# Expert rows of a mixture layer: scatter-add into the output against a stored row buffer that is gathered and added in SBUF

### What is the reference?

```python
x = x + attention_stack(layernorm(x))            # 8 layers, not touched
x = x + cross_attention(layernorm(x), ctx_512)   # not touched
h = layernorm(x).reshape(-1, 256)                # 2048 tokens
shared_out = swiglu(h, shared_gate, shared_up, shared_down)
logits = h @ gate_w.T                            # 8 experts
top_id = argmax(logits, axis=-1)
xs = h * sigmoid(max(logits, axis=-1))[:, None]
for e in range(8):
    xe = where((top_id == e)[:, None], xs, 0.0)
    routed_out += swiglu(xe, r_gate[e], r_up[e], r_down[e])
x = x + (shared_out + routed_out).reshape(16, 128, 256)
```

### Which lines change?

The routed result is no longer added in HBM. Each tile's result goes by a plain DMA, still issued by GpSimd, into a second buffer rows_out, laid out as rows_in. A new stage combine follows the experts: 16 indirect DMAs gather the rows of each sequence's tokens from rows_out into SBUF by the same ROW, VectorE adds them to X in four pieces (the first two pieces wait for the first eight gathers, the other two for the last eight), and the four stores of out, which stood in route, come behind these adds. The token numbers, with their 16 columns, their iotas and their load, are dropped, so that rows_in has 256 columns in place of 272.

```diff
-ROW_W = D + 16
...
         self.SGU = sb("SGU", [P, 2, KD, FF])
         self.SD = sb("SD", [P, FC, D])
         self.GT = sb("GT", [P, KD, E])
-        self.ZERO = sb("ZERO", [P, ROW_W])
-        self.rows_in = nc.dram_tensor("rows_in", (ROWS, ROW_W), F32, kind="Internal").ap()
-        self.shared_in, self.routed_in, self.zero_set, self.zeroed, self.shared_out = (
-            ctx.enter_context(nc.semaphore(n)) for n in ("shared_in", "routed_in", "zero_set", "zeroed", "shared_out"))
+        self.ZERO = sb("ZERO", [P, D])
+        self.rows_in = nc.dram_tensor("rows_in", (ROWS, D), F32, kind="Internal").ap()
+        self.rows_out = nc.dram_tensor("rows_out", (ROWS, D), F32, kind="Internal").ap()
+        self.shared_in, self.routed_in, self.zero_set, self.zeroed = (
+            ctx.enter_context(nc.semaphore(n)) for n in ("shared_in", "routed_in", "zero_set", "zeroed"))
...
-            nc.gpsimd.memset(ffn.ZERO[:, :], 0.0).then_inc(set0, 1)
-            pool.wait_ge(set0, 1)
-
-            nc.gpsimd.iota(ffn.ZERO[:, D:D + 1].bitcast(I32), pattern=[[0, 1]], base=SEQS * P, channel_multiplier=0
-                           ).then_inc(ffn.zero_set, 1)
+            nc.gpsimd.memset(ffn.ZERO[:, :], 0.0).then_inc(ffn.zero_set, 1)
             nc.gpsimd.memset(HALF[:, :], -0.5).then_inc(set0, 1)
             nc.gpsimd.memset(MASK[:, :, :], 1.0).then_inc(set0, 1)
             nc.gpsimd.memset(V1[:, :, :, XK:XK + 1], 1.0).then_inc(ones_set, 1)
-            pool.wait_ge(set0, 3)
...
-        route(nc, X, ident, ffn, EID, ROW, PSX, out)
-        experts(nc, ident, ffn, EID, PSX, out)
-
-
-def route(nc, X, ident, ffn, EID, ROW, PSX, out):
+        route(nc, X, ident, ffn, EID, ROW, PSX)
+        experts(nc, ident, ffn, EID, PSX)
+        combine(nc, X, ffn.rows_out, ROW, out)
+
...
-        ZN = sb("ZN", [P, SEQS, ROW_W])
+        ZN = sb("ZN", [P, SEQS, D])
...
-        @block.sync
-        def _(sp):
-            for q in range(TILES):
-                sp.wait_ge(upd, q + 1)
-                sp.dma_start(out[q * TS:(q + 1) * TS, :, :].rearrange("b s d -> s b d"), X[:, q * TS:(q + 1) * TS, :]
-                             ).then_inc(ffn.shared_out, 16)
...
-            nc.gpsimd.iota(ZN[:, :, D:ROW_W].bitcast(I32), pattern=[[P, SEQS], [0, ROW_W - D]], base=0, channel_multiplier=1
-                           ).then_inc(token, 1)
-
             pool.wait_ge(sc, 1)
             pool.wait_ge(zt_mm, TILES)
             for b in range(SEQS):
-                ins = nc.gpsimd.tensor_tensor(ZN[:, b, 0:D], ZN[:, b, 0:D], SC[:, b:b + 1].to_broadcast([P, D]), ALU.mult)
+                ins = nc.gpsimd.tensor_tensor(ZN[:, b, :], ZN[:, b, :], SC[:, b:b + 1].to_broadcast([P, D]), ALU.mult)
             ins.then_inc(xs, 1)
             pool.wait_ge(xs, 1)
-            pool.wait_ge(token, 1)
             pool.wait_ge(row, 1)
             pool.wait_ge(ffn.zeroed, 16)
             for b in range(SEQS):
...
-                    ins = nc.vector.tensor_scalar(ZN[:, b, 0:D], X[:, b, :], MV[:, b, 0:1], RSTD[:, b:b + 1], ALU.subtract,
+                    ins = nc.vector.tensor_scalar(ZN[:, b, :], X[:, b, :], MV[:, b, 0:1], RSTD[:, b:b + 1], ALU.subtract,
...
-        TOKEN = sb("TOKEN", [P, RT])
-        token_in = sem("token_in")
...
-                sp.dma_start(XU[:, j, :], ffn.rows_in[bass.ds(u * P, P), 0:D]).then_inc(xu_in[j], 16)
+                sp.dma_start(XU[:, j, :], ffn.rows_in[bass.ds(u * P, P), :]).then_inc(xu_in[j], 16)
 
             for j in range(2):
                 load(0, j)
-            sp.dma_start(TOKEN[:, :], ffn.rows_in[:, D].rearrange("(u p) -> p u", p=P), allow_slow_non_contiguous=True
-                         ).then_inc(token_in, 16)
             with sp.Fori(1, PAIRS, 1) as i:
                 for j in range(2):
                     load(i, j)
@@ -1567,15 +1549,15 @@
 
         @block.gpsimd
         def _(pool):
-            tokens = out.rearrange("b s d -> (b s) d")
-            pool.wait_ge(token_in, 16)
-            pool.wait_ge(ffn.shared_out, 16 * TILES)
-            for u in range(RT):
+            def store(i, j):
+                u = 2 * i + j
                 pool.wait_ge(ou, u + 1)
-
-                pool.indirect_dma_start(out=tokens, out_offset=bass.IndirectOffsetOnAxis(TOKEN[:, u:u + 1].bitcast(U32), 0),
-                                        in_=OU[:, u % 2, :], in_offset=None, bounds_check=SEQS * P - 1, oob_is_err=False,
-                                        compute_op=ALU.add).then_inc(stored[u % 2], 16)
+                pool.dma_start(ffn.rows_out[bass.ds(u * P, P), :], OU[:, j, :]).then_inc(stored[j], 16)
+
+            with pool.Fori(0, PAIRS, 1) as i:
+                for j in range(2):
+                    store(i, j)
+            store(PAIRS, 0)
             pool.wait_ge(stored[0], 16 * (PAIRS + 1))
             pool.wait_ge(stored[1], 16 * PAIRS)
...
+def combine(nc, X, rows_out, ROW, out):
+    with ExitStack() as ctx:
+        def sem(name):
+            return ctx.enter_context(nc.semaphore(name))
+
+        RO = ctx.enter_context(nc.sbuf_tensor("RO", [P, SEQS, D], F32))
+        ro_in = [sem(f"ro_in{h}") for h in range(2)]
+        ready, written = sem("ready"), sem("written")
+        block = ctx.enter_context(nc.Block())
+
+        @block.sync
+        def _(sp):
+            for t in range(TILES):
+                sp.wait_ge(ready, t + 1)
+                sp.dma_start(out[t * TS:(t + 1) * TS, :, :].rearrange("b s d -> s b d"),
+                             X[:, t * TS:(t + 1) * TS, :]).then_inc(written, 16)
+            sp.wait_ge(written, 16 * TILES)
+
+        @block.gpsimd
+        def _(pool):
+            for b in range(SEQS):
+                pool.indirect_dma_start(out=RO[:, b, :], out_offset=None, in_=rows_out[:, :],
+                                        in_offset=bass.IndirectOffsetOnAxis(ROW[:, b:b + 1], 0)
+                                        ).then_inc(ro_in[b // (SEQS // 2)], 16)
+
+        @block.vector
+        def _(dve):
+            for t in range(TILES):
+                bs = slice(t * TS, (t + 1) * TS)
+                dve.wait_ge(ro_in[t // 2], 16 * SEQS // 2)
+                nc.vector.tensor_tensor(X[:, bs, :], X[:, bs, :], RO[:, bs, :], ALU.add).then_inc(ready, 1)
```

More of the change, by code:

```diff
@@ L961, in _ @@
             nc.gpsimd.memset(V1[:, :, :, XK:XK + 1], 1.0).then_inc(ones_set, 1)
-            pool.wait_ge(set0, 3)
+            pool.wait_ge(set0, 2)
             nc.gpsimd.affine_select(out=MASK[:, :, :], in_=MASK[:, :, :], compare_op=ALU.is_ge, fill=0.0, base=0,
@@ L1261, in mixture, with route @@
         PSX = ctx.enter_context(nc.psum_tensor("PSX", [P, 8, 512], F32))
-        route(nc, X, ident, ffn, EID, ROW, PSX, out)
-        experts(nc, ident, ffn, EID, PSX, out)
-def route(nc, X, ident, ffn, EID, ROW, PSX, out):
+        route(nc, X, ident, ffn, EID, ROW, PSX)
+        experts(nc, ident, ffn, EID, PSX)
+        combine(nc, X, ffn.rows_out, ROW, out)
+def route(nc, X, ident, ffn, EID, ROW, PSX):
     with ExitStack() as ctx:
@@ L1305, in route @@
         SGU, SD, GT = ffn.SGU, ffn.SD, ffn.GT
-        consts, before_set, v0, r0, xs, scattered, token = (
-            sem(n) for n in ("rconsts", "before_set", "rv0", "rr0", "rxs", "scattered", "rtoken"))
+        consts, before_set, v0, r0, xs, scattered = (
+            sem(n) for n in ("rconsts", "before_set", "rv0", "rr0", "rxs", "scattered"))
         zt_mm, lg_mm, pre_mm, g_mm, u_mm, o_mm = (
@@ L1523, in _, with experts @@
             added(TILES - 1)
-def experts(nc, ident, ffn, EID, PSX, out):
+def experts(nc, ident, ffn, EID, PSX):
     with ExitStack() as ctx:
```

### What does the profiler show before the change?

One profiled execution on the slowest core, in us unless ns is written; L12 is line 12 of the kernel. 1 busy time (PEld: TensorE's weight loads), 2 busy tenths in 40 slices (PEclk: granted clock), 3 DMA queues, 4 the chain that ended last, 5 costly groups with the idle time before them and its releaser, 6 DMA issues. The chain is left out here.

```text
span 3093.4 us, 37714 instructions
## 1 busy us (share of the span) xinstructions
PE 2884.1 (93%) x12878; PEld 2312.9 (75%) x12879; DVE 2398.8 (78%) x3522; ACT 1817.2 (59%) x2732; POOL 893.5 (29%) x576
## 2 busy tenths in 40 slices
PE   5799999999999999999999999999999985997999
PEld 4587888788878887888788878887888874775555
DVE  7779888888888888888888888888888835773111
ACT  4566666666666666666666666666666632442122
POOL 5004231423143314331433143314331124332212
PEclk9899999999999999999999999999999997996999
DMA  4000000000100000001000100010000008000121
GB/s 134 1 1 26 21 13 35 25 22 15 35 22 23 15 35 22 24 15 35 22 23 15 35 22 23 16 35 22 23 16 19 1 0 280 0 0 1 50 44 30
DMA packets 64067, 92.35 MB, mean 30 GB/s; under 512 B 16513, under 2 KB 44417, under 8 KB 61825
## 3 DMA queue, kind: packets, MB, share of 16 engines
q1 hardware_dynamic: 59792, 85.55, 8.7%
q0 software_dynamic: 4080, 4.34, 0.8%
HBM read 80.24 MB, written 10.54 MB: 29 GB/s over the span
## 5 line engine op out<-in xcount | busy, mean ns | idle before, releaser
L333 PE MATMUL PS<-XTHI,WHI 128*128 128x512 f32 x1536 | 625.4, 407 | 55.6 <-DVE EX L633 30.5
L335 PE MATMUL PS<-XTHI,WLO 128*128 128x512 f32 x1536 | 606.9, 395 | 0.0
L334 PE MATMUL PS<-XTLO,WHI 128*128 128x512 f32 x1536 | 602.3, 392 | 0.0
L535 ACT ACTIVATE ATT<-INV,CC,CE 128x128 f32<-128x128 f32 x1024 | 431.9, 484 | 273.3 <-DVE INV L685 167.9
L375 PE MATMUL Y<-W2S,H 128*128 128x256 f32 x2048 | 464.2, 383 | 2.3 <-DVE T L705 1.4
L375 PE MATMUL Y<-WO,ATT 128*128 128x256 f32 x2048 | 455.4, 381 | 5.2 <-ACT ATT L535 5.2
L375 PEld LDWEIGHTS Y<-WO,ATT 128*128 128x128 f32 x2048 | 390.5, 191 | 61.9 <-ACT ATT L535 4.1
L375 PEld LDWEIGHTS Y<-W2S,H 128*128 128x128 f32 x2048 | 390.8, 192 | 58.0 <-DVE T L705 1.8
L258 POOL TENSOR_TENSOR RSTD<-MV,EPS 128x4 f32<-128x4 f32 x68 | 18.6, 274 | 1304.5 <-DVE MV L720 1298.8
L333 PEld LDWEIGHTS PS<-XTHI,WHI 128*128 128x128 f32 x1536 | 291.2, 190 | 123.5 <-issue 43.8
L335 PEld LDWEIGHTS PS<-XTHI,WLO 128*128 128x128 f32 x1536 | 290.6, 189 | 65.8
(11 more groups left out here) (186 smaller groups left out, 4783.5 us busy)
## 6 DMA issues: line engine op xcount, KB each, us to landing
STAGE<-L_attn_Wkvq SPq DMA_DIRECT2D x64, 384.0 KB, 4.0
WO<-L_attn_Wo SPq DMA_DIRECT2D x8, 1024.0 KB, 4.8
W2S<-L_attn_W SPq DMA_DIRECT2D x8, 1024.0 KB, 5.2
STAGE<-L_attn_W SPq DMA_DIRECT2D x32, 256.0 KB, 5.0
WGU<-L_ffn_r_gate SPq DMA_DIRECT2D x8, 512.0 KB, 10.3
WGU<-L_ffn_r_up SPq DMA_DIRECT2D x8, 512.0 KB, 9.8
WD<-L_ffn_r_down SPq DMA_DIRECT2D x8, 512.0 KB, 10.2
rows_in<-ZERO SPq DMA_DIRECT2D x1, 3128.0 KB, 16.7
```

The source lines that it names most:

```text
L333: nc.tensor.matmul(out, whi[:, kc, :], xhi[:, kc, :], start=(kc == 0), stop=False)
L334: nc.tensor.matmul(out, whi[:, kc, :], xlo[:, kc, :], start=False, stop=False)
L335: ins = nc.tensor.matmul(out, wlo[:, kc, :], xhi[:, kc, :], start=False, stop=(kc == KD - 1))
L535: ins = nc.scalar.activation(ATT[:, 2 * p + i, ss], INV[:, b, i, ss], ACT.Identity, scale=CE[:, b, k:k + 1], bias=CC[:, b, k:k + 1])
```

### How long did it take before?

| | us |
|---|---|
| median of 3 runs | 3092.61 |
| lowest, highest | 3082.55, 3095.21 |
| the profiled execution's own time | 3095.21 |
| its span | 3093.4 |
| stretch 2855 to 2943 (shared expert, most of route), TensorE busy | 77.43 of 88 |
| stretch 2943 to 3088 (experts), TensorE busy | 138.40 of 145 |

### Did it help?

New time over old: 1.0072, so slower.

| | before | after |
|---|---|---|
| median of 5 runs, us | 3092.61 | 3110.84 |
| lowest, highest, us | 3082.55, 3095.21 | 3107.61, 3114.46 |
| profiled execution, its own time and span, us | 3095.21, 3093.4 | 3121.35, 3119.4 |

Slower by a ratio of 1.0072, 95% interval 1.0051 to 1.0091; the ratio of the two medians alone is 1.0059. The medians differ by 18.2 us and the two traces by 26.0 us: the profiled execution of the kernel after is not among its five runs and took 6.9 us more than the slowest of them. In four traces that follow, of kernels that are alike up to the experts (but for the stores of out, which one of them keeps in route), the last add of the shared expert ends anywhere between 2933.3 and 2938.0 us, and in these two at 2942.3 and 2942.9 us.

What follows compares the result with a forecast made beforehand. The prediction took TensorE to pace the expert loop, with the added work all exposed behind the last store, mainly GpSimd's gathers. Added 28.0 us less 2.3 us removed gave +25.7 us, 3118 us, range 3106 to 3131 us.

Steps and rivals of the forecast that it cites:

- head of the experts: Start of the expert stage: first load of rows no longer behind shared output and token load, about -1 us.
- last result: copy's end to store's issue: End of the expert loop: the wait on the previous store was only beside the product's own end, nothing gained.
- that store, issue to what follows: Last expert result's store: landing shrinks from 3.8 us to about 2.5 us, -1.3 us.
- crossing into the new stage: Between experts and combine: about 0.8 us, as from the last shared add to the experts' first load.
- 15 gather pitches: In combine: gathers issued one after the other by GpSimd at the scatter's pitch of 1.27 us, 19.0 us.
- last gather to its add: In combine: the last gather lands 2.5 us after its start, and the second half of the adds waits for it.
- two adds: In combine, after the last gather: two adds of 128x1024 at about 1.28 us each, 2.6 us.
- last store to the end: End of the kernel: the last store of 512 KB of out, 3.1 us.
- The expert loop hides the stores: Expert loop: TensorE sets the pace, so cheaper stores are hidden for 22 of 23 units.
- the prediction's rivals: Gathers in combine: pitch of 0.6 us, 10 us less; or 1.56 us plus 0.3 us, 3127 us. No separate chances given.
- The stages before: Ahead of the experts: dropping the token iota and 16 extra columns, beside a busy TensorE, gives 0 us.

### Why was the prediction right, and which of its steps missed?

The prediction was 25.7 us more, 3118 us, in a range of 3106 to 3131 us; the kernel took 3110.84 us, 18.2 us more by the medians (ratio 1.0072, interval 1.0051 to 1.0091), and its trace grew by 26.0 us. The cause of the slowdown is the new chain behind the last expert result: a tail (end of the last copy of a result to the end of the kernel) of 33.3 us in place of 5.8 us. 19.0 us of it are GpSimd issuing 16 gathers one after the other, with nothing else left to do in the kernel. The mechanism and its largest term were right. That the sum agrees with the trace to 0.3 us is in part luck, as the misses below nearly cancel. The sum of its terms, predicted against measured:

| term | predicted, us | measured, us | how |
|---|---|---|---|
| head of the experts | -1 | -2.2 | last shared add to last copy, 145.28 to 143.12 |
| last result: copy's end to store's issue | 0 | -0.5 | 0.78 to 0.30 |
| that store, issue to what follows | -1.3 | -2.8 | 5.02 (to the end of the kernel) to 2.25 (to the first gather, when it stands in the experts' own stage) |
| crossing into the new stage | +0.8 | +2.8 | 5.09 from the store to the first gather, 2.25 in one stage |
| 15 gather pitches | +19.0 | +19.0 | 3091.45 to 3110.48 |
| last gather to its add | +2.5 | +2.8 | 3110.48 to 3113.24 |
| two adds | +2.6 | +2.4 | 2.36 |
| last store to the end | +3.1 | +3.8 | 3115.60 to 3119.4 |
| sum | +25.7 | +25.4 (before rounding) | |

- **The expert loop hides the stores: right.** TensorE paced the loop at 5.82 us for each tile in both kernels. GpSimd's 1.56 us of issue for an adding store, or 0.54 us for a plain one, lay in its idle time. With the plain stores alone, and the new stage left out, the kernel took 3088.14 us beside 3088.44 us before (ratio 0.9999, 0.9989 to 1.0009): making 23 stores cheaper was worth 3.4 us at the most. The last product ends at 3087.15 us in the kernel before, 6.3 us before the end (5.4 us is what follows the end of the stretch at 3088). The wait on the previous store that the profile names before the last issue (1.63 us) set nothing: the last adding store followed the end of its copy by 0.78 us, as the one before it did (3084.41 to 3085.19).
- **Gathers at the scatter's pitch, all exposed: right.** 1.25 us for most and 1.27 us on average, against the scatter's 1.27 us. Neither of the prediction's rivals came: not half that pitch, and not the 1.86 us that an adding store would take by the prediction. With 8 gathers the tail fell from 33.3 to 25.0 us. With 16 gathers of half the bytes it stayed at 32.7 us, and the pitch at 1.25 us, so the time goes into GpSimd's issue, and fewer bytes would not help. The Trainium skill, page "DMA: Bandwidth & Descriptors", section "Anatomy of one DMA — SWDGE (gpsimd) path", puts a DMA issued by GpSimd at about 2.0 us plus its bytes at 436e3 bytes per us, with most of the 2.0 us spent waiting for the write to be confirmed. By that an estimate for 128 KB is 2.3 us; this trace has 2.0 us for a plain store of a result, and the measurement decides. The same section calls the generation of descriptors small and variable. Here GpSimd is busy for 0.95 us with each gather, and with the 0.30 us between two of them that is what sets the pitch.
- **The crossing, 0.8 us: wrong step, mis-sized.** It was read from the crossing between route and experts, from the last shared add to SyncE's first load, where GpSimd had issued its last DMA 60 us earlier. Even of that 0.8 us about 0.5 us was SyncE issuing the last store of out; without that store, in the kernel after, it was 0.27 us. The new crossing, from GpSimd's own store to GpSimd's first gather, measured 2.84 us. With the gathers moved into the experts' own stage the first of them started 2.25 us after the last store in place of 5.09 us, and the tail fell from 33.3 to 30.4 us.
- **The last store, -1.3 us: wrong step, mis-sized.** The 3.8 us to landing used for the last adding store are a median of all 23; the last two, shown below, landed in 2.7 us and moved 0.00 MB, since all their rows were unused ones that the bound drops. So the landing itself, 2.7 to 2.0 us, gave only 0.7 us. The other 2.3 us of the 5.02 us to the end passed behind that landing, while the kernel closed, and the prediction left them out; with the plain stores alone and no new stage it was 2.4 us. The new order ends in a store by SyncE instead: its last two landed 3.0 and 3.4 us after their issue, and the kernel ended 3.8 us after the issue of the last. This term (-2.8) was forecast too small by 1.5 us and the crossing (+2.8) too small by 2.0 us: the two misses nearly cancel, which is luck.
- **The head, -1 us: right in kind, too small, and half of its reason was wrong.** The first load of rows no longer stands behind a store of 512 KB, so TensorE waited 3.73 us for it and not 5.12 us. The load of the token numbers has no part in that: without it, but with that store in its place, the wait was 5.02 us. Of the 2.2 us, 0.5 us is the earlier issue of the load and 0.9 us its quicker arrival (2.1 us from its issue to TensorE's start, not 3.0 us). The other 0.8 us was not forecast, and may be scatter: the first 8 large matmuls behind that wait had a granted clock of 0.66 in place of 0.58 and took 5.54 us, not 6.35 us.
- **The stages before: unchanged, as forecast.** With the plain stores and the narrower rows, but without the new stage, the kernel's median moved by only -0.3 us. The length of these stages differs between traces by up to 9.6 us, and by that much between the kernel after and the one with 8 gathers, which are the same up to there (2942.9 and 2933.3 us). The gap between the medians' 18.2 us and the traces' 26.0 us is within that scatter. The ratio's interval, 15.8 to 28 us, holds both.

The last two adding stores of the kernel before, in the DMA view from 3086 us on (queue: packets, MB, share; then issues and us to landing):

```profile
q0 software_dynamic: 288, 0.00, 1.9%
...
out<-OU,TOKEN POOLq DMA_INDIRECT x2, 2.7
```

The granted clock behind the head's second gain: the kernel before, the kernel after, and the kernel with gathers of half the bytes, each in the stretch of the first 8 gate and up products (length; busy time of TensorE, its weight load, VectorE, ScalarE and GpSimd; granted clock; DMA share; GB/s).

```profile
2948.30:2954.70 6.40, 6.35 (x8) 2.43 (x8) 0.00 (x0) 0.70 (x2) 0.00 (x0) 0.58 0.11 34
```

```profile
2947.60:2953.20 5.60, 5.54 (x8) 2.16 (x8) 0.00 (x0) 0.64 (x2) 0.00 (x0) 0.66 0.10 28
```

```profile
2942.40:2949.10 6.70, 6.55 (x8) 2.52 (x8) 0.00 (x0) 0.72 (x2) 0.00 (x0) 0.56 0.10 31
```

The two levels are 1.2 and 2.4 GHz (0.5 and 1.0), so all three stretches lie mostly at the lower level, behind a wait in which TensorE had almost nothing to do. The shorter wait alone does not bring an earlier return to the higher one. The third kernel waited for 3.81 us, about as long as the kernel after (3.73 us), and its 8 products took 6.55 us, more than the 6.35 us of the kernel before behind 5.12 us. With 8 gathers, and with the gathers in the experts' stage, the waits were 3.79 and 3.83 us and the products took 5.33 and 5.16 us. What decides it was not tested.

What stays open: what GpSimd does in the 2.84 us of the crossing, and whether it is long because a DMA of GpSimd comes right before it. The trace shows only that no engine works in it.

### What carries over to other kernels?

Work that is hidden in a loop paced by another engine is free, however clumsy it looks; moving it behind the loop, in a form that looks cheaper, can put it on the path in full. Price such a move by the number of instructions that become serial at the end (here 16 x 1.25 us) and not by bytes: first ask what of it could be issued while TensorE still works. Take the price of a stage crossing from one between the same engines and behind the same kind of work, and a landing from the last DMA of its kind, not from the median of a busy loop.

### What did the runs show of the hardware that was not expected?

- An indirect gather of 128 rows costs GpSimd 0.94 to 0.97 us of issue (1.02 us for the first) whether the rows have 512 bytes or 1 KB, as much as the scatter's 0.96 us; the adding scatter costs 1.56 us, even for the last two, which moved 0.00 MB, and a plain store of 128 rows 0.54 us.
- The stage boundary between GpSimd's last store and its first gather cost 2.84 us. From VectorE's last shared add to SyncE's first load, across the boundary in front of the experts, it took 0.27 us, and 0.79 us where SyncE also issued a store there. Both kernels whose last work is a DMA of GpSimd went on for 2.3 to 2.4 us after it had landed.
- A gather issued 1.1 us after SyncE began to store 1 MB had its add start 4.61 us later, against 2.76 us where those stores had been issued 6.1 us before it; the DMA engines were busy for 0.87 of that time, against 0.36.
- One gather, issued while VectorE added two SBUF tiles of 128x1024, took 1.10 us in place of 0.95 us, and 1.12 us with the gathers in the experts' stage; with 8 gathers the one in the same place took 1.00 us, and beside adds of 128x512 0.94 us. The reason was not tested apart.
